# Moving work between engines in a state-space mixer and a quantised feed-forward layer

**Profile.** One profiled execution on the slowest core, in us unless ns is written; L12 is line 12 of the kernel. 1 busy time (PEld: TensorE's weight loads), 2 busy tenths in 40 slices (PEclk: granted clock), 3 DMA queues, 4 the chain that ended last, 5 costly groups with the idle time before them and its releaser, 6 DMA issues. The chain is left out here.

```text
span 1775.4 us, 33044 instructions
## 1 busy us (share of the span) xinstructions
PE 1515.1 (85%) x8859; PEld 1088.7 (61%) x8882; DVE 1579.2 (89%) x3068; ACT 911.4 (51%) x1576; POOL 763.1 (43%) x825
## 2 busy tenths in 40 slices
PE   4478999999999998999998999899998994488887
PEld 1256666777676776766766777677676773244443
DVE  5844999999989999998999999989999997799997
ACT  3733554555454544544445454455544541477775
POOL 4421444444444444444444454444544442244442
PEclk9999999999999999999999999999999997799999
DMA  9512222222222222222222222221222215200000
GB/s 288 208 39 70 65 72 75 69 73 65 73 68 69 70 72 67 67 69 70 62 75 69 69 70 71 68 68 68 71 71 67 73 51 191 107 13 18 18 18 31
DMA packets 74890, 133.12 MB, mean 75 GB/s; under 512 B 11780, under 2 KB 23694, under 8 KB 72920
## 3 DMA queue, kind: packets, MB, share of 16 engines
q1 hardware_dynamic: 73512, 127.93, 22.3%
q0 software_dynamic: 1280, 4.20, 0.9%
HBM read 116.22 MB, written 15.86 MB: 74 GB/s over the span
## 5 line engine op out<-in xcount | busy, mean ns | idle before, releaser
L1025 POOL TENSOR_TENSOR y_acc<-y_acc,sq 128x128 f32<-128x128 f32 x384 | 231.5, 603 | 239.5 <-ACT sq L829 224.4
L1043 POOL TENSOR_TENSOR c_dec<-e_row,c_t 128x512 f32<-128x512 f32 x192 | 283.7, 1478 | 116.0 <-DMA e_row<-ecum_scratch 76.5
L709 PE MATMUL p_proj<-x_hi,wi_hi 128*128 128x512 f32 x768 | 219.5, 408 | 54.1 <-DVE conv L964 47.5
L960 DVE SCALAR_TENSOR_TENSOR conv<-p_proj,half,conv 128x511 f32<-128x511 f32 (+2 forms) x288 | 214.4, 745 | 8.3 <-ACT conv L839 1.5
L933 DVE TENSOR_TENSOR g_lo<-gate,g_hi 128x256 fp32r<-128x256 f32 x192 | 176.8, 921 | 45.0 <-ACT g_hi L826 42.3
L1039 POOL TENSOR_TENSOR h_dec<-h_next,e_row 128x256 f32<-128x256 f32 x96 | 69.8, 727 | 338.0 <-DVE h_next L1004 335.5
L854 ACT ACTIVATE th_x<-conv 128x512 f32<-128x512 f32 x96 | 60.7, 633 | 299.0 <-DVE conv L964 299.0
L709 PE MATMUL p_proj<-x_lo,wi_hi 128*128 128x512 f32 x768 | 212.8, 399 | 0.0
L709 PE MATMUL p_proj<-x_hi,wi_lo 128*128 128x512 f32 x768 | 211.9, 398 | 0.0
L709 PEld LDWEIGHTS p_proj<-x_hi,wi_hi 128*128 128x128 f32 x768 | 140.1, 191 | 107.4 <-DVE conv L964 72.6
L1314 POOL TENSOR_TENSOR u<-ff_h,g 128x512 f32<-128x512 f32 x64 | 95.5, 1492 | 176.0 <-DVE ff_h L1442 176.0
(11 more groups left out here) (189 smaller groups left out, 3188.2 us busy)
## 6 DMA issues: line engine op xcount, KB each, us to landing
e_row<-ecum_scratch SPq DMA_DIRECT2D x192, 256.0 KB, 3.2
w_raw<-in_w_ffn SPq DMA_DIRECT2D x12, 1024.0 KB, 8.4
stage<-in_w_in SPq DMA_DIRECT2D x48, 256.0 KB, 3.5
stage<-in_w_ffn SPq DMA_DIRECT2D x48, 256.0 KB, 3.6
cols<-cum_scratch SPq DMA_DIRECT2D x384, 2.0 KB
stage<-in_w_out SPq DMA_DIRECT2D x24, 256.0 KB, 2.8
tern_scratch<-piece SPq DMA_DIRECT2D x48, 128.0 KB, 1.8
tern<-tern_scratch SPq DMA_DIRECT2D x12, 512.0 KB, 5.5
```

The lines of the kernel that those rows point to most:

```text
L709: last = pe.matmul(out, w[c], x[c], start=(p == 0 and c == 0), stop=(p == len(passes) - 1 and c == len(w) - 1))
L960: dve.scalar_tensor_tensor(out=cv[:, back:], in0=p_proj[j % 2][:, 0:SEQ - back], scalar=half[:, 6 * j + tap:6 * j + tap + 1], in1=cv[:, ba ...
L1025: pool.tensor_tensor(k["y_acc"][:, at], k["y_acc"][:, at], sq[:, j, :], ALU.add).then_inc(sqa_done, 1)
L1043: pool.tensor_tensor(c_dec[:, :, :], e_row[:, :, :], k["c_t"][:, at].unsqueeze(1).to_broadcast([P, GH, P]), ALU.mult).then_inc(cdec_done, 1)
```

**Starting point.**

| | before |
|---|---|
| median of 3 runs | 1774.52 us (1772.32 to 1776.07) |
| profiled execution: time, span | 1777.24 us, 1775.4 us |
| busy over the span | TensorE 85%, VectorE 89%, ScalarE 51%, GpSimd 43% |
| 600 to 1200 us (mixer): busy us | TensorE 552.64, VectorE 559.13, ScalarE 298.48, GpSimd 278.44 |
| 1530 to 1740 us (feed-forward, 210 us): busy us | TensorE 175.31, VectorE 199.38, ScalarE 163.68, GpSimd 89.32 |

**Computes.**

```python
# mixer, per token and head
dA = jnp.exp(A * dt_t)[..., None, None]
h = dA * h + B_t[..., :, None] * x_t[..., None, :]
y_t = jnp.einsum('bhnp,bhn->bhp', h, C_t) + D_param[None, :, None] * x_t
...
y = _rms(y, inner_norm_w)          # mean of y*y over all 3072 channels
y = y * jax.nn.silu(z)
out = y @ out_proj_w.T

# feed-forward
def _act_quant(x):
    scale = 127.0 / jnp.clip(jnp.max(jnp.abs(x), axis=-1, keepdims=True), 0.0001, None)
    y = jnp.clip(jnp.round(x * scale), -128, 127) / scale
...
swish = jax.nn.silu(_linear_bit(x, w1, g1))
x_v = _linear_bit(x, w2, g2)
h = swish * x_v
return _linear_bit(h, w3, g3)
```

**Change tried.** In the mixer, `x_dec` is made by four ScalarE activations, one per head, instead of one VectorE multiplication, and the copy of the last exponents goes to ScalarE too, now in every slot. `y` has one buffer. The squares of two slots lie side by side, and GpSimd adds them at once in every second slot. In the feed-forward, ScalarE scales and rounds in one activation with a bias of MAGIC + OFFSET and a float32 result; TensorE turns the low 16 bits of each number, and the copy out of PSUM reads them as int16 and subtracts OFFSET. The hidden row's scaling goes from VectorE to ScalarE in the same way. The one-element steps of the reciprocal root have one tensor operand and scalar operands.

```diff
@@ -29,6 +29,7 @@
+I16 = mybir.dt.int16
@@ -51,6 +52,7 @@
+OFFSET = 17280.0
@@ -523,11 +525,11 @@
-        y = sb("y", [P, 2, GT, P])
+        y = sb("y", [P, GT, P])
...
-        sq = sb("sq", [P, GT, P])
+        sq = sb("sq", [P, GT, 2, P])
@@ -820,13 +822,27 @@
+                i, q = s // CHUNKS, s % CHUNKS
+                if q < CHUNKS - 1 and exists(g, s):
+                    wait(act, xtok_done, 8, g, x_count(i, GT - 1))
+                    wait(act, elast_done, 16, g, s + 1)
+                    wait(act, s_done, 12, g, state_count(i, q) - 1)
+                    for h in range(GH):
+                        ins = act.activation(x_dec[:, h, :], x_tok[:, i % 2, q, h * HEAD:(h + 1) * HEAD], ACT.Identity,
+                                             scale=e_last[:, s % 2, h:h + 1])
+                    ins.then_inc(xdec_done, 1)
                 if exists(g, s - 1):
...
-                    wait(act, sqa_done, 32, g, 2 * (s - 1))
-                    act.activation(sq[:, :, :], y[:, (s - 1) % 2, :, :], ACT.Square).then_inc(sq_done, 1)
+                    wait(act, sqa_done, 16, g, 2 * ((s - 1) // 2))
+                    act.activation(sq[:, :, (s - 1) % 2, :], y[:, :, :], ACT.Square).then_inc(sq_done, 1)
+                if exists(g, s + 1):
+                    wait(act, e_done, 16, g, s + 2)
+                    wait(act, xdec_done, 12, g, state_count((s - 1) // CHUNKS, (s - 1) % CHUNKS))
+                    act.activation(e_last[:, (s + 1) % 2, :].unsqueeze(2), m_t[:, (s + 1) % 2, :, P - 1:P], ACT.Identity
+                                   ).then_inc(elast_done, 1)
@@ -916,27 +932,14 @@
-                    dve.tensor_tensor(gate[:, :, :], y[:, (s - 1) % 2, :, :],
+                    dve.tensor_tensor(gate[:, :, :], y[:, :, :],
...
-                i, q = s // CHUNKS, s % CHUNKS
-                if q < CHUNKS - 1 and exists(g, s):
-                    wait(dve, xtok_done, 8, g, x_count(i, GT - 1))
-                    wait(dve, s_done, 12, g, state_count(i, q) - 1)
-                    wait(dve, elast_done, 12, g, state_count(i, q))
-                    dve.tensor_tensor(x_dec[:, :, :],
-                                      x_tok[:, i % 2, q, :].rearrange("p (h c) -> p h c", h=GH),
-                                      e_last[:, s % 2, :].unsqueeze(2).to_broadcast([P, GH, HEAD]), ALU.mult
-                                      ).then_inc(xdec_done, 1)
                 if exists(g, s - 1):
...
-                if exists(g, s + 1) and (s + 1) % CHUNKS < CHUNKS - 1:
-                    wait(dve, e_done, 16, g, s + 2)
-                    wait(dve, xdec_done, 12, g, state_count((s - 1) // CHUNKS, (s - 1) % CHUNKS))
-                    dve.tensor_copy(e_last[:, (s + 1) % 2, :].unsqueeze(2), m_t[:, (s + 1) % 2, :, P - 1:P]
-                                    ).then_inc(elast_done, 1)
@@ -972,8 +975,7 @@
                 if exists(g, s + 1):
...
-                    if (s + 1) % CHUNKS < CHUNKS - 1:
-                        wait(dve, elast_done, 12, g, state_count((s + 1) // CHUNKS, (s + 1) % CHUNKS))
+                    wait(dve, elast_done, 16, g, s + 2)
@@ -991,9 +993,10 @@
                 if exists(g, s):
...
-                    wait(dve, sq_done, 16, g, s - 1)
+                    wait(dve, sq_done, 16, g, s)
+                    wait(dve, gate_done, 16, g, s)
                     for j in range(GT):
-                        ins = dve.scalar_tensor_tensor(out=y[:, s % 2, j, :], in0=conv[:, i % 2, j, q * P:(q + 1) * P],
+                        ins = dve.scalar_tensor_tensor(out=y[:, j, :], in0=conv[:, i % 2, j, q * P:(q + 1) * P],
@@ -1017,12 +1020,13 @@
         def _(pool):
             def body(g, s):
...
-                if exists(g, s - 1):
+                if exists(g, s - 1) and s % 2 == 0:
...
-                    at = slice(((s - 1) % SLOTS) * P, ((s - 1) % SLOTS + 1) * P)
+                    at = slice(((s - 2) % SLOTS) * P, ((s - 2) % SLOTS + 2) * P)
                     for j in range(GT):
-                        wait(pool, sqa_done, 32, g, 2 * (s - 1) + j)
-                        pool.tensor_tensor(k["y_acc"][:, at], k["y_acc"][:, at], sq[:, j, :], ALU.add
+                        wait(pool, sqa_done, 16, g, s - 2 + j)
+                        pool.tensor_tensor(k["y_acc"][:, at], k["y_acc"][:, at],
+                                           sq[:, j, :, :].rearrange("p n t -> p (n t)"), ALU.add
@@ -1078,7 +1082,7 @@
-        q12 = sb("q12", [P, 2, DIM], BF16)
+        q12 = sb("q12", [P, 2, DIM])
@@ -1087,7 +1091,7 @@
-        q3 = sb("q3", [P, HIDDEN], BF16)
+        q3 = sb("q3", [P, HIDDEN])
@@ -1104,11 +1108,11 @@
-        prep_step, u12_done, deq_done = sem("prep_step"), sem("u12"), sem("deq")
+        prep_step, deq_done = sem("prep_step"), sem("deq")
...
-        hid_step, u3_done, q3_done = sem("hid_step"), sem("u3"), sem("q3")
+        hid_step, q3_done = sem("hid_step"), sem("q3")
@@ -1131,6 +1135,10 @@
         def number(t):
...
+        def low_half(a, at):
+            return a.bitcast(BF16)[:, 2 * at:2 * (at + P):2]
         def slots(eng, body):
@@ -1184,7 +1192,7 @@
-                        last = pe.transpose(p_q[:, w * KT + c, :], q12[:, w, c * P:(c + 1) * P], k["ident_b"][:, :])
+                        last = pe.transpose(p_q[:, w * KT + c, :], low_half(q12[:, w, :], c * P), k["ident_b"][:, :])
             def turn_hidden(t, half):
@@ -1193,7 +1201,7 @@
-                    last = pe.transpose(p_h[half][:, c, :], q3[:, at:at + P], k["ident_b"][:, :])
+                    last = pe.transpose(p_h[half][:, c, :], low_half(q3[:, :], at), k["ident_b"][:, :])
             def up(t, n):
@@ -1244,30 +1252,31 @@
             def scaled_inputs(t):
...
+                wait(act, qt_done, 1, t)
...
-                    act.activation(u12[:, w, :], u12[:, w, :], ACT.Copy, scale=scale12[:, w:w + 1], bias=MAGIC
-                                   ).then_inc(u12_done, 1)
-            def quantised_inputs(t):
-                for w in range(2):
-                    wait(act, u12_done, 2, t, w + 1)
-                    wait(act, qt_done, 1, t)
-                    act.activation(q12[:, w, :], u12[:, w, :], ACT.Copy, bias=-MAGIC).then_inc(q12_done, 1)
+                    act.activation(q12[:, w, :], u12[:, w, :], ACT.Copy, scale=scale12[:, w:w + 1],
+                                   bias=MAGIC + OFFSET).then_inc(q12_done, 1)
+            def scaled_hidden(t):
+                wait(act, hid_step, HIDDEN_STEPS, t, HIDDEN_STEPS)
+                wait(act, ht_done, 2, t)
+                act.activation(q3[:, :], u3[:, t[1] % 2, :], ACT.Copy, scale=scale3[:, 0:1], bias=MAGIC + OFFSET
+                               ).then_inc(q3_done, 1)
             def copy_inputs(t):
...
-                act.activation(q_t[:, t[1] % 2, :, :], p_q[:, :, :], ACT.Copy).then_inc(qtc_done, 1)
+                act.activation(q_t[:, t[1] % 2, :, :], p_q[:, :, :].bitcast(I16), ACT.Copy, bias=-OFFSET
+                               ).then_inc(qtc_done, 1)
             def copy_hidden(t, half):
...
-                act.activation(q3_t[:, half * HH:(half + 1) * HH, :], p_h[half][:, :, :], ACT.Copy
-                               ).then_inc(htc_done, 1)
+                act.activation(q3_t[:, half * HH:(half + 1) * HH, :], p_h[half][:, :, :].bitcast(I16), ACT.Copy,
+                               bias=-OFFSET).then_inc(htc_done, 1)
...
-            quantised_inputs((0, 0))
@@ -1280,8 +1289,6 @@
-                    if n == 0 and exists(tile(t, 1)):
-                        quantised_inputs(tile(t, 1))
@@ -1295,9 +1302,7 @@
                 if exists(tile(t, 2)):
                 if exists(u):
...
-                    wait(act, u3_done, 1, u, 1)
-                    wait(act, ht_done, 2, u)
-                    act.activation(q3[:, :], u3[:, u[1] % 2, :], ACT.Copy, bias=-MAGIC).then_inc(q3_done, 1)
+                    scaled_hidden(u)
@@ -1410,26 +1415,21 @@
                 elif step < 13 and step % 3 == 1:
...
-                    ins = dve.tensor_tensor(t3[:, :], rb3[:, :], rb3[:, :], ALU.mult)
+                    ins = dve.tensor_scalar(t3[:, :], rb3[:, :], rb3[:, 0:1], None, ALU.mult)
                 elif step < 13 and step % 3 == 2:
-                    ins = dve.scalar_tensor_tensor(out=t3[:, :], in0=t3[:, :], scalar=-0.5, in1=ms3[:, :],
-                                                   op0=ALU.mult, op1=ALU.mult)
+                    ins = dve.tensor_scalar(t3[:, :], t3[:, :], -0.5, ms3[:, 0:1], ALU.mult, ALU.mult)
                 elif step < 13:
-                    ins = dve.scalar_tensor_tensor(out=rb3[:, :], in0=t3[:, :], scalar=1.5, in1=rb3[:, :],
-                                                   op0=ALU.add, op1=ALU.mult)
+                    ins = dve.tensor_scalar(rb3[:, :], t3[:, :], 1.5, rb3[:, 0:1], ALU.add, ALU.mult)
                 elif step == 13:
                 elif step == 14:
...
+                    wait(dve, q3_done, 1, t)
                 elif step == 15:
...
```

(10 more changed lines are left out.)

**Effect.** Change in run time: +1.4%.

| | before | after |
|---|---|---|
| median | 1773.42 us | 1795.87 us (1790.3 to 1807.25) |
| ratio to before, 95% interval | | 1.0138 (1.0083 to 1.0192) |
| profiled execution: span | 1775.4 us | 1805.5 us |
| end of the mixer (start of its last `acc`) | 1484.3 us | 1543.2 us |
| from there to the end | 291 us | 262 us |

What follows compares the result with a forecast made beforehand. It took VectorE and TensorE as both nearly full in the mixer (559 and 553 us busy of 600), so only VectorE gains that TensorE can follow count: 1774.5 - 25 (last exponents) - 20 (feed-forward) = 1729 us, range 1690 to 1768.

Steps and rivals of the forecast that it cites:

- the paired squares: Mixer, GpSimd: squares added in pairs were to cost GpSimd a little less; no time was given for it.
- The rival that it named: Mixer: four ScalarE operations ahead of the rounded gate delay VectorE's subtraction 0.5 us in 144 slots; 1801 us, slower 0.10.
- The last exponents: Mixer: taking them off VectorE frees 38 us, of which about 25 us were counted as gain.
- The feed-forward: Stage after the mixer: an earlier last product, about 1.3 us a tile, times 15 tiles, gains 20 us.
- The one-element steps of 745 ns: Feed-forward, VectorE: three at 0.745 us, with one tensor operand they may no longer wait for GpSimd.
- A tile: Feed-forward: one takes about 14.6 us before the change, and its last product comes about 1.3 us earlier.

**Why the prediction was wrong.**

It forecast 1729 us, 45 us less, and the kernel took 1795.87 us, 22 us more. The main cause is the pairing of the squares on GpSimd, which it had put down as a small gain ("cost GpSimd a little less"): with the squares of each slot added by themselves again, and all else of the change in place, the kernel took 1744.2 us, 52 us less.

- **The step that failed** is the one that priced the paired squares by GpSimd's own busy time. That fell indeed, from 606 to 525 us over the mixer. But GpSimd was never the limit, at 606 busy us of 1292; what counts is when, and how long at a time, it keeps VectorE's operations with two SBUF operands waiting. A 128-column addition took 0.63 us, a 256-column one 0.94 us. Short operations but in bursts in every second slot (a slot is one step of 128 tokens): 1772 us. Long ones, one per slot: 1773 us. Both together: 1796 us; neither: 1744 us. Length and rhythm cost 22 to 30 us each.
- **How length costs** is shown in part. In one slot looked at, a delay of 0.27 us in one VectorE operation lets the head addition (three columns, the last step of a convolution, for which TensorE's projections wait) lose a race against GpSimd's decayed C, a 512-column operation. It lost 32 times of 96 instead of 11, at 0.9 us each. Moved ahead of the convolution's other operations (the taps), it no longer ends that path, and the kernel took 1773 us, 23 us less. These waits alone don't set the time: there were 37 with long operations in every slot, at 1773 us. And VectorE's busy time did not grow with length alone (1069 us, against 1068 with short ones): another operation waits, not VectorE longer.
- **How the rhythm costs** its share was not isolated. With short operations in bursts the projections' wait for the convolution was 43 us, as with single squares, but the wait of TensorE's transposes of x was 26 us instead of 14. That is 12 of the 14 us that TensorE was idle longer; the other 15 us of the longer mixer are busy time at a lower mean clock.
- **TensorE's clock** takes half of the loss. Over the mixer TensorE is idle 31 us longer than with single squares (129 against 98) and busy 31 us longer with the same instructions (1219 against 1189), at a granted clock of 0.96 against 0.99. The trace has 26 stretches at the lower clock (1.2 instead of 2.4 GHz), 96 us in all, against 8 and 27 us with single squares; in one of them four matmuls took 2.07 us instead of 1.10. 14 of the 26 follow a wait of about 2 us of the projections (2 with single squares), and 11 follow the wait for a part of the output weights (`wo_lo`), which grew from 2.2 to mostly 2.75 us (6 with single squares). With the head addition moved ahead, the mixer was 26 us shorter, of which 23 us were TensorE's busy time. The Trainium skill ("TensorE: Matmul & The Clock Gate", Part 1) has the clock at one of just two levels, the lower one after idling; these traces agree. The prediction left this out.
- **The rival that it named** (ScalarE's four operations ahead of the rounded gate hold up the subtraction on VectorE) happened and was not the cause by itself. The subtraction's wait grew from 18.8 to 91.9 us per 600 us of mixer. But with single squares it was 94.1 us and the mixer was no longer than with the old one; and with the multiplication back on VectorE the wait went to 21 us and the kernel still took 1782 us. VectorE had that time to spare; TensorE was the one that had none. The pairs cost 39 us without the move (1782 against 1743, the exponents' move in the first), the move nothing without the pairs (1744), and both 53 us, so about 14 us are of the two together. With the pairs in place, moving the four operations behind the gate was even worth 26 us; the wait only fell to 67 us, and how that gained is not shown. That the rival's price, 1801 us, lies near the measured 1796 is chance.
- **The last exponents, forecast at 25 us,** gave nothing that can be seen. With single squares, both the exponents and the decayed x on ScalarE, the kernel took 1744.2 us, and with the old mixer 1743.2 us. No run has the exponents alone on ScalarE, so what is shown is the sum of the two moves. VectorE's busy time in the mixer fell by 139 us without any effect (1207 to 1068): it was 93% busy, but a part of that was waiting inside instructions, and TensorE ran at 92%.
- **The feed-forward** was right in direction, and undersized: forecast 20 us, measured 31 us with its change alone. The one-element steps of 745 ns went to 205 ns, as supposed, though only one kind of the three took 745 ns; the others took 476 and 148 ns. A tile was put at 14.6 us and took 14.0, and 12.4 after, where 1.3 us of gain was counted. No run has its parts one by one, so which of them gave the time stays open.

**What to carry to other kernels.**

Price an operation on GpSimd beside a busy VectorE by how long it keeps the other waiting at a time, and where in the slot it falls, not by its share of busy time: joined into longer operations and bunched in every second slot, the additions were cheaper on GpSimd and cost 52 us. A long wait that a change has made is a suspect only until a variant shows the same wait without the loss; and where several parts change at once, putting each back alone told in one go what the rows could not. Where two engines race within a tenth of a microsecond for the same thing, put the small operation that the bottleneck waits for where it can't lose, as with the head addition ahead of the taps: worth 23 us here, though it then waited at its new place. A short wait of a busy TensorE can cost twice, once as idle time and once in its clock: 31 us each here.

**What the runs showed of the hardware.**

- A three-column addition of two SBUF operands on VectorE took 0.16 us free and 1.21 us when it came 0.07 us behind a 1.26 us GpSimd operation; the taps, which read PSUM, took 0.745 us on average before and after. The Trainium skill ("SBUF — State Buffer", section "SBUF: two separate sides") says that the pair of SBUF ports that VectorE and GpSimd share is held for the whole instruction by whoever starts first; the trace agrees, as the addition ended together with that operation.
- In the feed-forward, one-element steps with one tensor operand and a scalar operand took 204 to 214 ns on average beside a busy GpSimd, where the same steps with two tensor operands took 476, 148 and 745 ns.
- Gaps of about 2 us on TensorE, between stretches in which it was busy, were often followed by the lower clock. In the changed mixer 25 of its 26 stretches at the lower clock follow a gap of 1.9 to 2.8 us: all nine gaps of 2.75 us were followed by it, and 16 of the 29 others over 1.7 us. With the head addition first, only four of nine gaps of 2.65 us were followed by it, so the length of one gap alone does not decide it. One gap of the changed mixer, in its timeline, and the granted clock (0.50) right behind it, in the row of a stretch:

```profile
649.91 1.22 PE L711 MATMUL p_o<-wo_lo,g_hi 128*128 128x512 f32 x2 [2.75 <-DVE wo_lo L888]
650.00:653.00 3.00, 3.00 (x19) 2.02 (x19) 2.89 (x6) 0.01 (x1) 0.00 (x0) 0.50 0.26 92
```

- ScalarE took 0.714 us for 512 columns and 1.99 us for 2048, scaled and with float32 out; unscaled and with bfloat16 out it had taken 0.617 and 1.91 us.
